# First attention with each head on half of the partitions, loads issued earlier, weight pieces issued by GpSimd

**Trace summary.** How to read it: one execution, slowest core, us unless ns; L and a number is a source line. 1 busy time by engine, 2 the same in 40 slices (tenths; PEclk the granted TensorE clock), 3 DMA queues, 4 the chain that set the end, 5 groups by cost and what they waited for, 6 DMA issues and landing times.

```text
span 552.9 us, 8761 instructions; the slowest of 8 cores (544.2 to 552.9 us)
## 1 busy us (share of the span) xinstructions
PE 445.7 (81%) x3042; PEld 232.8 (42%) x3072; DVE 353.8 (64%) x1111; ACT 279.3 (51%) x423; POOL 88.2 (16%) x104
## 2 busy tenths in 40 slices
PE   0866868999999999999989998999764342488778
PEld 0432322333333333334324677889432100155577
DVE  3686879998989999999803465354555454453133
ACT  2572324566757676666776462161778201065532
POOL 9300110231414141404021000000500000000000
PEclk9895679999999999999999999999889566598879
DMA  7233101020101020110000000000014251000000
GB/s 189 74 92 102 52 21 32 7 72 5 60 20 56 21 53 26 39 38 4 0 3 1 1 1 0 1 1 1 15 43 92 82 111 67 21 3 3 1 2 19
DMA packets 27659, 19.75 MB, mean 36 GB/s; under 512 B 14560, under 2 KB 25696, under 8 KB 27424
## 3 DMA queue, kind: packets, MB, share of 16 engines
q1 hardware_dynamic: 26304, 18.74, 12.3%
q10 hardware_dynamic: 1312, 0.46, 0.3%
HBM read 14.65 MB, written 4.33 MB: 34 GB/s over the span
## 4 chain that ended last, share of the span: by engine, by line
PE 54%; DVE 17%; ACT 9%; DMA 9%; issue 8%; SPq 3%; ACTq 0%; DVEq 0%
PE PS L1329 15%; PE PS L1236 11%; PE PS L1203 8%; PE PS L1220 8%; DVE mx L861 5%; DMA KT_B<-scratch_k 4%; DVE masked L855 3%; DVE parts L749 2%; ACT parts L558 2%; PE PS L1458 2%; DMA w_qkv_a<-in_w_qkv_a 2%; PE PS L1446 2%; SPq L418 2%; PE PS L1244 2%; ACT attn_mem L562 1%
## 5 line engine op out<-in xcount | busy, mean ns | idle before, releaser
L613 ACT ACTIVATE work<-PS 128x1024 f32<-128x1024 f32 (+1 forms) x192 | 146.9, 811 | 84.6 <-PE PS L1220 83.4
L855 DVE CUSTOM_DVE_ANT_0 masked<-PS,mask_wide 128x128 bf16<-128x128 f32 (+3 forms) x256 | 112.8, 485 | 14.8 <-PE PS L1203 13.2
L1203 PE MATMUL PS<-KT,QT 96*128 96x512 bf16 (+3 forms) x384 | 111.2, 350 | 7.7 <-DVE mx L861 3.1
L1220 PE MATMUL PS<-QT,KT 128*128 128x512 bf16 (+3 forms) x360 | 87.9, 330 | 5.2 <-DMA QT<-mT 2.0
L861 DVE TENSOR_REDUCE mx<-PS 128x1 f32<-128x512 f32 x128 | 83.0, 684 | 7.8 <-PE PS L1203 7.2
L1236 PE MATMUL PS<-work,V 128*32 128x512 f32 (+3 forms) x768 | 82.8, 504 | 0.6 <-POOL work L513 0.2
L513 POOL TENSOR_SCALAR_AFFINE_SELECT work<-work 128x512 f32<-128x512 f32 x64 | 40.7, 635 | 224.3 <-ACT work L613 224.3
L1203 PEld LDWEIGHTS PS<-KT,QT 96*128 96x128 bf16 x384 | 32.5, 100 | 89.2 <-DVE mx L855 39.0
L1220 PEld LDWEIGHTS PS<-QT,KT 128*128 128x128 bf16 x384 | 35.3, 100 | 31.1 <-ACT work L613 7.0
L1432 PE MATMUL PS<-KT_B,QT_B 128*128 128x512 bf16 x42 | 19.4, 556 | 25.4 <-DMA KT_B<-scratch_k 24.3
L1329 PE MATMUL PS<-xnT_high,w_high 128*128 128x512 f32 (+1 forms) x96 | 35.9, 374 | 0.9 <-DVE xnT_low L803 0.6
(11 more groups left out here) (130 smaller groups left out, 691.3 us busy)
## 6 DMA issues: line engine op xcount, KB each, us to landing
scratch_a<-attn_mem SPq DMA_DIRECT2D x4, 512.0 KB, 3.3
w_piece<-in_w_gate_up SPq DMA_DIRECT2D x8, 256.0 KB, 2.5
QT<-scratch_a SPq DMA_DIRECT2D x16, 96.0 KB
scratch_k<-attn_mem SPq DMA_DIRECT2D x8, 192.0 KB, 3.6
KT_B<-scratch_k SPq DMA_DIRECT2D x2, 576.0 KB
x<-in_x SPq DMA_DIRECT2D x2, 512.0 KB, 8.9
QT<-scratch_a SPq DMA_DIRECT2D x16, 64.0 KB
w_piece<-in_w_down SPq DMA_DIRECT2D x4, 256.0 KB, 2.7
```

The costliest lines, as they stand in the source:

```text
L613: nc.scalar.activation(PT[:, step % 3, 2 * half:2 * half + 2, off:NT], PS[:, 2 * half:2 * half + 2, off:NT], ACT.Exp, scale=SCALE_A).then_ ...
L855: last = nc.vector.tensor_tensor_reduce(out=masked[:, (len(UNITS) * g + n) % 2, x0 * w:(x0 + 1) * w], in0=PS[:, bank, x0 * w:(x0 + 1) * w] ...
L1203: last = nc.tensor.matmul(dst, QT[0:MAX_ROW, g % 3, i // CHUNK, h, i % CHUNK * P:(i % CHUNK + 1) * P], KT[0:MAX_ROW, g, k0:k0 + w], start= ...
L1220: last = nc.tensor.matmul(PS[:, h, off:NT], KT[:, g, j * P:(j + 1) * P], QT[:, g % 3, c, h, off:NT], start=True, stop=True)
```

**Timings so far.**

- median of 3 runs: 555.49 us (554.63 to 557.57)
- the profiled execution: 554.62 us
- its span on the slowest core: 552.9 us
- spans of the 8 cores: 544.2 to 552.9 us
- TensorE busy: 445.7 us, 81%
- VectorE busy: 353.8 us, 64%
- ScalarE busy: 279.3 us, 51%
- GpSimd busy: 88.2 us, 16%

**Task.**

```python
x = x + attn_a(layernorm(x))   # 32 heads of 8 dims, 8 kv heads, rope, causal
x = x + ffn(layernorm(x))      # silu(gate) * up, then down
x = x + attn_b(layernorm(x))   # 16 heads, causal
x = x + ffn(layernorm(x))

def attn_a(x):                 # x is 2 x 1024 x 256
    q, k, v = rope(x @ wq), rope(x @ wk), x @ wv    # each kv head serves 4 heads
    scores = q . k / sqrt(8), masked to keys at or before the query
    return softmax(scores) @ v @ wo
```

**Change tried.** Heads 0 and 1 of a group stand in rows 0 to 63, heads 2 and 3 in rows 64 to 127. In each half, 48 rows hold the parts and the last three the maximum; the rest of QT is zero, and KT is filled with ones first. k is therefore loaded into both halves, and a load of one chunk takes 12 DMAs in place of 6. QT has half of its former size. A unit of S is one head with one or two tiles; the heads go in the order 0, 2, 1, 3. The T of one half step covers one head of each half of the rows. The transfer of the maximum is two DMAs, and the loads of q and k are issued ahead of it, for group 1 both chunks and later one chunk each. GpSimd issues its own weight pieces, each right after the split of the one before. The order of the small maximum tensors changes with it, and that of the probabilities in PT.

```diff
@@ -47,9 +47,11 @@
 ROW_A = PARTS * DA
 BLOCKS_A = -(-(HEADS_A + KV_A) * ROW_A // P)
 MAX_ROW = 96
+HEAD_ROWS = P // 2
+MAX_A = HEAD_ROWS - PARTS
 Q_RUNS_A = [(0, 3, 0), (0, 2, 3 * DA), (0, 1, 5 * DA)]
 K_RUNS_A = [(0, 3, 0), (1, 2, 3 * DA), (2, 1, 5 * DA)]
-LOADS_A = len(Q_RUNS_A) + len(K_RUNS_A)
+LOADS_A = 2 * (len(Q_RUNS_A) + len(K_RUNS_A))
 SCALE_A = float(DA) ** -0.5
@@ -69,6 +71,7 @@
 OFF = [max(0, j - 4 * c) * P for c, j in CHUNK_STEP]
 LAST_STEP = [max(n for n, (cc, _) in enumerate(CHUNK_STEP) if cc == c) for c in range(CHUNKS)]
 LEAD, BEHIND = 3, 2
+HEAD_ORDER = (0, 2, 1, 3)
 PROJECTIONS = {7: [("W", 0, 0), ("W", 0, 1)], 8: [("Y", 0, 0), ("W", 0, 2)], 9: [("Y", 0, 1), ("W", 0, 3)],
                10: [("Y", 0, 2), ("Y", 0, 3)]}
@@ -82,23 +85,22 @@
 def max_units():
     units = []
-    for i in range(TILES):
-        full = i // 4
-        if full:
-            units += [(i, 0, [h], 0, NT) for h in range(HG)]
-        w = (i % 4 + 1) * P
-        if 2 * w <= NT:
-            n = NT // w if w != 3 * P else 1
-            units += [(i, full, list(range(h, h + n)), full * NT, w) for h in range(0, HG, n)]
-        else:
-            units += [(i, full, [h], full * NT, w) for h in range(HG)]
+    for c in range(CHUNKS):
+        first = c * CHUNK
+        if c:
+            for i in range(first, first + CHUNK):
+                units += [(c, h, [(i, 1, 0, NT, False)]) for h in HEAD_ORDER]
+        for tiles in ((first + 3,), (first, first + 2), (first + 1,)):
+            segments = [(i, 2 * c, c * NT, (i - first + 1) * P, True) for i in tiles]
+            units += [(c, h, segments) for h in HEAD_ORDER]
     return units
 UNITS = max_units()
-UNITS_OF_CHUNK = [[n for n, u in enumerate(UNITS) if u[0] // CHUNK == c] for c in range(CHUNKS)]
+WIDTH = [sum(w for _, _, _, w, _ in segments) for _, _, segments in UNITS]
+UNITS_OF_CHUNK = [[n for n, u in enumerate(UNITS) if u[0] == c] for c in range(CHUNKS)]
 def attention_a_plan():
...
@@ -150,7 +152,7 @@
         if owed and (now >= owed[0][0] or what == "T" and g == owed[0][1][1] and CHUNK_STEP[n // 2][0] == owed[0][1][2]):
             whole.append(owed.pop(0)[1])
         whole.append(piece)
-        now += {"S": len(UNITS[n][2]) * UNITS[n][4] if what == "S" else 0, "T": 2 * (NT - OFF[n // 2 % STEPS]),
+        now += {"S": WIDTH[n] if what == "S" else 0, "T": 2 * (NT - OFF[n // 2 % STEPS]),
                 "V": 4 * (NT - OFF[n % STEPS]), "O": 2 * NT, "W": 2 * DIM, "Y": 4 * KC * DIM}[what]
         if piece in last_unit:
             owed.append((now + (MAX_DELAY if piece[1] else 0), last_unit[piece]))
@@ -236,9 +238,9 @@
         V = sb("V", [P, TILES, HEADS_B, VCOL])
         masked = sb("masked", [P, 2, NT], BF16)
         mask_wide = sb("mask_wide", [P, NT])
-        mx = sb("mx", [P, CHUNKS + 1, CHUNK, HG])
-        neg_rest = sb("neg_rest", [P, HG, CHUNK])
-        neg_m = sb("neg_m", [P, PARTS, HG, CHUNK], BF16)
+        mx = sb("mx", [P, CHUNKS + 1, HG, CHUNK])
+        neg_rest = sb("neg_rest", [P, 2, 2 * CHUNK])
+        neg_m = sb("neg_m", [P, 2, PARTS, 2 * CHUNK], BF16)
         mT = sb("mT", [PARTS * HG * CHUNK, P], BF16)
         mx_b = sb("mx_b", [P, GROUPS_B, 3, HG])
         neg_rest_b = sb("neg_rest_b", [P, HG, OWN_TILES])
@@ -275,7 +277,7 @@
             def att_a_sb(name, shape, dt):
                 return att_a_ctx.enter_context(nc.sbuf_tensor(name, shape, dt))
-            QT = att_a_sb("QT", [P, 3, CHUNKS, HG, NT], BF16)
+            QT = att_a_sb("QT", [P, 3, CHUNKS, HG // 2, NT], BF16)
             KT = att_a_sb("KT", [P, KV_A, SEQ], BF16)
             work = att_a_sb("work", [P, 3 * HG * NT], F32)
         PT = work[:, :].rearrange("p (s h q) -> p s h q", s=3, h=HG)
@@ -364,50 +366,42 @@
                     for c in chunks:
                         done = aa.early if g + c == 0 else A_LOADED[g % 3]
                         t = slice(c * NT, (c + 1) * NT)
-                        for part, n, row in Q_RUNS_A:
-                            sp.dma_start(QT[row:row + n * DA, g % 3, c, :, :],
-                                         src[part * DA:(part + n) * DA, :, t]).then_inc(done, 16)
-                        for part, n, row in K_RUNS_A:
-                            sp.dma_start(KT[row:row + n * DA, g, t],
-                                         scratch_a[head + part * DA:head + (part + 1) * DA, t].unsqueeze(0)
-                                         .broadcast_to([n, DA, NT])).then_inc(done, 16)
+                        for top in range(2):
+                            for part, n, row in Q_RUNS_A:
+                                row += top * HEAD_ROWS
+                                sp.dma_start(QT[row:row + n * DA, g % 3, c, :, :],
+                                             src[part * DA:(part + n) * DA, 2 * top:2 * top + 2, t]).then_inc(done, 16)
+                            for part, n, row in K_RUNS_A:
+                                row += top * HEAD_ROWS
+                                sp.dma_start(KT[row:row + n * DA, g, t],
+                                             scratch_a[head + part * DA:head + (part + 1) * DA, t].unsqueeze(0)
+                                             .broadcast_to([n, DA, NT])).then_inc(done, 16)
                 def load_max(g, c):
                     sp.wait_ge(s.mT_copied, CHUNKS * g + c + 1)
-                    sp.dma_start(QT[MAX_ROW:MAX_ROW + PARTS, g % 3, c, :, :].rearrange("r h t -> r (h t)"),
-                                 mT[:, :]).then_inc(s.m_loaded, 16)
-                def load_weights(n):
...
-                    sp.dma_start(dst, src).then_inc(s_in.w_piece, 16)
+                    for top in range(2):
+                        row = top * HEAD_ROWS + MAX_A
+                        n = PARTS * 2 * CHUNK
+                        sp.dma_start(QT[row:row + PARTS, g % 3, c, :, :].rearrange("r h t -> r (h t)"),
+                                     mT[top * n:(top + 1) * n, :]).then_inc(s.m_loaded, 16)
                 store((0, CHUNK))
-                sp.wait_ge(s_in.pad, 3)
+                sp.wait_ge(s_in.pad, 2)
                 load(0, [0])
                 store((CHUNK, TILES))
                 load(0, [1])
-                for g in range(GROUPS_A):
+                load_max(0, 0)
+                load(1, range(CHUNKS))
+                load_max(0, 1)
+                for g in range(1, GROUPS_A):
+                    if g < GROUPS_A - 1:
+                        load(g + 1, [0])
                     load_max(g, 0)
                     if g < GROUPS_A - 1:
-                        load(g + 1, range(CHUNKS))
-                    if g < W_GROUPS:
-                        load_weights(W_EACH * g)
+                        load(g + 1, [1])
                     load_max(g, 1)
-                    if g < W_GROUPS:
-                        load_weights(W_EACH * g + 1)
             def attention_b(s, q):
                 def store(units):
@@ -483,16 +477,25 @@
             pool.wait_ge(s_in.values_zero, 1)
             nc.gpsimd.memset(V[:, :, 0:KV_A, DA:DA + 1], 1.0).then_inc(s_in.values_one, 1)
+            nc.gpsimd.memset(KT[:, :, :].bitcast(F32), ONES_PAIR).then_inc(s_in.pad, 1)
             nc.gpsimd.memset(QT[:, :, :, :, :].bitcast(F32), 0.0).then_inc(s_in.pad, 1)
-            nc.gpsimd.memset(KT[0:MAX_ROW, :, :].bitcast(F32), 0.0).then_inc(s_in.pad, 1)
-            pool.wait_ge(s_in.values_one, 1)
-            pool.wait_ge(s_in.pad, 2)
-            nc.gpsimd.memset(KT[MAX_ROW:P, :, :].bitcast(F32), ONES_PAIR).then_inc(s_in.pad, 1)
-            pool.wait_ge(s_in.pad, 3)
             pool.wait_ge(s_in.own_masks, 32)
             nc.gpsimd.tensor_copy(mask_cols[:, :], mask_cols_f[:, :]).then_inc(s_in.own_ready, 1)
+            def load_weights(n):
...
+                pool.dma_start(dst, src).then_inc(s_in.w_piece, 16)
             def split_weights(n):
@@ -502,6 +505,10 @@
                 pool.wait_ge(s_in.split_high, n + 1)
                 nc.gpsimd.tensor_tensor(w_low[:, piece], w_piece[:, :], w_high[:, piece].bitcast(F32),
                                         ALU.subtract).then_inc(s_in.split_low, 1)
+                if n + 1 < W_PIECES:
+                    load_weights(n + 1)
+            load_weights(0)
             for g in range(GROUPS_A):
                 for step in DIAGONAL:
@@ -601,7 +608,7 @@
                     n = CHUNKS * g + c
                     wait(act, s.mT_ready, n + 1)
-                    wait(act, s.m_loaded, 16 * n)
+                    wait(act, s.m_loaded, 2 * 16 * n)
                     bank = RING[TURN["M", g, c] % len(RING)]
                     nc.scalar.activation(mT[:, :], PSB[0:PARTS * HG * CHUNK, bank, 0:P],
                                          ACT.Copy).then_inc(s.mT_copied, 1)
@@ -841,31 +848,32 @@
             def attention_a(s, q):
                 def reduce_unit(g, n):
-                    i, half, heads, k0, w = UNITS[n]
-                    c = i // CHUNK
+                    c, h, segments = UNITS[n]
```

(91 more changed lines are left out.)

**Forecast.** The prediction took VectorE to become the floor of the first attention's steady part, with TensorE time removed. Its terms summed as 555.5 - 9 - 2 - 1.5 + 5.5 = 548.5 us, said as 549, range 540 to 557.

**After the run.** Change in run time: +2.6%.

The changed kernel took 571.04 us as a median (569.85 to 585.97; the upper end is a disturbed execution and is left out of the ratio), the kernel before 556.32 us on the same chip. The ratio is 1.0259, with a 95% interval from 1.0214 to 1.0305: the change costs about 14 us. The profiled execution has a span of 567.8 us on its slowest core, 558.4 to 567.8 us over the cores. The mean granted clock of a core is 0.856 to 0.875, where it was 0.904 to 0.916.

What follows compares the result with a forecast made beforehand.

Steps and rivals of the forecast that it cites:

- Two heads in two halves of the array overlap: First attention: the two back-to-back matmuls of a transposed pair overlap; plain scores, coming one at a time, overlap less.
- VectorE gets back 9 of its 13.6 idle us in the even part: Steady part, 97 to 276 us: VectorE idles about 13.6 us, and two thirds of it, 9 us, comes back.
- The weight pieces have slack: Loading of weight pieces during the first attention: they and the later loads have slack, so no time was counted for them.
- 2 us come back from 70 to 84 us: From 70 to 84 us, where VectorE idles for 3.59 us at a clock of 0.76, 2 us are gained.
- its way to the other side: Steady part: TensorE, less busy, gets a lower clock and stays the bound; near 560 us; slower by over 0.5% had 0.14.
- 1.5 us in the drain: Drain of the first attention, TensorE busy for 11.89 of 14 us and ScalarE for 10.69: 1.5 us are gained.
- 5.5 us at the start for the doubled issues: Start, SyncE's doubled issues: first score some 3 us later, second chunk's load perhaps 2.5 us more; 5.5 us lost.

**Why the prediction was wrong.**

The main cause of the slower time, the largest part by the runs, is one that the prediction gave no term: GpSimd issuing the weight pieces itself. Put into the kernel before as the only change, it took 562.8 us against 554.8. The second part is the doubled loads, which brought that to 568.5 us. Together they are 1.0249 times before, where the whole change is 1.0259 (1.0214 to 1.0305). All the rest of it, the halves of rows, their overlap, their clock and the new order, adds up to nothing that can be measured.

Times of stretches are means over the 8 cores, taken between ScalarE's copies of the maximum, of which each of the 8 groups has two. The even part is the stretch of five groups from the fifth to the fifteenth copy; in it the two halves of a group took 8.7 and 20.0 us before.

- **Two heads in two halves of the array overlap.** Right. At full clock a pair of transposed scores of 512 columns took 0.39 us in place of 0.60.
- **VectorE gets back 9 of its 13.6 idle us in the even part.** This step failed. It took VectorE's idle time for time that a faster TensorE would give back. VectorE still waited: from 124 to 150 us it idled for 1.92 us after 1.86. The even part grew from 143.6 to 147.3 us. In the kernel before, the issues on GpSimd as the only change made that stretch 148.8 us, 5.2 more. The halves of the array give back about 2 (149.3 with full rows in the changed kernel, 147.3 with halves). As an estimate they would give back 3.8 at full clock: where a core's clock fell, the long half of a group took 21.0 us in place of 19.8, which comes to 1.8 us a core.
- **The weight pieces have slack.** This failed too, and it is the step with the largest price: 8.0 us, where the prediction had nothing. With the issues on GpSimd put alone into the kernel before, the issue of 0.56 us stood in GpSimd's own order, ahead of two masks; those then ran back to back, and VectorE's small operation on the maximum, 0.17 us, ended only with them after 1.58 us. TensorE then waited for a bank for 1.74 us in place of 0.32. Over six groups that operation grew by 4.9 us a core, and the six short halves that hold it by 6.0 (52.1 to 58.0). In the changed kernel the same operation mostly took 1.00 us at such places; it grew by 3.1 us a core, and the short halves by 3.6 (52.1 to 55.7). With that issue moved behind the two masks, and all else left as changed, the operation was back to 0.21 us in the mean and the kernel took 1.0194 times before in place of 1.0259, about 3.6 us less, though the two intervals meet; 1.4 us of it lie in the short halves. So in the changed kernel the share of the issues is smaller than the 8.0 us in the kernel before, and its full size is open: what the other issue of a group costs there was not tried apart.
- **2 us come back from 70 to 84 us.** Failed, with the sign turned. With halves of rows the first two groups ran at the lower level of the clock: 0.59 from 60 to 80 us and 0.50 from 80 to 100, after 0.76 and 0.95, each on the slowest core. From the first to the fifth copy the changed kernel needs 68.3 us, with full rows 65.6, the kernel before 62.3. The prediction had the fall of the clock as its way to the other side, but by TensorE being less busy. That reason does not hold for these groups: with the plain scores of the kernel before over 64 rows in place of 96, and nothing else changed, TensorE was busy for 20.00 of 20 us at 0.51. The Trainium skill, TensorE: Matmul & The Clock Gate, What's actually happening, has the clock set by how busy the engine has been; here an engine without a gap stayed down, and the rows in use went with it. The measurement decides.
- **1.5 us in the drain.** Right in kind, with 0.8 us (21.6 to 20.8).
- **5.5 us at the start for the doubled issues.** Right in kind, and in size for the loads as a whole: on top of GpSimd's issues they cost 5.7 us. The first scores began at 46.83 us in place of 44.13, the 3 us that were said. But by the first copy of the maximum only 3.3 us were lost (54.5 after 51.2), so not all of it lies at the start.

So of the sum, -9 and -2 were not there, and +8 for the issues was missing. Against that, the gain of the halves (2.0 us in the even groups and 1.2 in the last stretch, against full rows) and their loss by the clock (2.7 us) came out nearly even. With full rows in the changed kernel, at a clock of 0.90 to 0.92 and without the overlap, the time was 568.2 us, ratio 1.0253: that shows that the halves and their clock together are not where the 14 us went. The prediction had a fall of the clock as its way to a slower kernel; that the kernel became slower for another reason in the main does not make it right.

Giving the issues back to SyncE did not help in the changed kernel. It took 595.8 us; SyncE then waited 92.8 us for splits, with the doubled loads behind them, and TensorE waited 28.2 us for keys. Why the changed kernel runs its first groups at the lower clock and later ones mostly at 1.00 stays open: 64 rows in place of 96 brought the clock down in the first groups and not in the later ones.

**What to carry to other kernels.**

An issue that is moved to an engine "with nothing to do" moves that engine's next instructions; look at what runs beside them, above all at small VectorE operations on SBUF next to GpSimd, and whose buffer waits behind them. Two engines that are both over 90% busy and feed each other through a small ring each idle at places of their own: idle time of the one is not what a faster other one gives back, unless the waits say so. Count about 0.1 us for each change between 64 and 128 rows, unless an overlap beside it pays for that, and price halves of rows with the clock that they are granted.

**What the runs showed of the hardware.**

- An instruction of VectorE on 128 x 16 elements took 0.16 to 0.18 us at all 96 places read in the kernel before, and 1.58 us when GpSimd had an issue and two masks in a row; it ended within 0.03 us of GpSimd's last (142.50 and 142.47 us).
- Plain scores over 64 rows among transposed ones over 128 cost 31.8 us a group in place of 28.7, both at a clock of 1.00.
- TensorE was granted 0.51 in a stretch in which it was busy for 20.00 of 20 us, with plain scores over 64 rows in place of 96.
- An issue of a weight piece took 0.37 us on SyncE and 0.56 us on GpSimd; those of the second weight 0.40 and 0.73 us.
